# The tail of a two-layer transformer kernel: earlier reads of three DRAM sums, and VectorE on two batches in alternation

## The chip, the cores and the metric

The kernel runs on one core of one Trainium2 chip. The metric is the device time of one execution in microseconds, and the median over several executions is compared. In the profile the engines are PE (TensorE), DVE (VectorE), ACT (ScalarE), POOL (GpSimd) and SP (SyncE, which here issues most of the transfers and computes nothing).

## What is computed

Eight batches of 256 tokens with 256 features go through two layers. Each layer has an attention part and a feed-forward part, each with a normalisation, a scale and shift taken from a condition vector, and a gate row on its result. The part that matters here is the last one, the feed-forward of layer 1. It is a mixture of 16 experts, of which each token takes 6, with a shared expert beside them:

```python
scores = jax.nn.softmax(x @ gate_w.T, axis=-1)
topk_w, topk_ids = lax.top_k(scores, TOP_K)
...
    y = _swiglu(x, w13_e, w2_e)
    return (acc + c_e[:, None] * y, None)
out, _ = lax.scan(body, jnp.zeros_like(x), (w13, w2, combine.T))
out = out + _swiglu(x, sw13, sw2)
```

and at the end of the layer, per batch, `x = x + gb * ffn(h)`, with `gb` one gate row of 256 values.

## The kernel before

Tokens are in tiles of 128 rows (P = 128), two tiles to a batch (TT = 2), eight batches (NB = 8). The residual x stays in SBUF (residual, XA in the code, `xboth(b)` for the two tiles of a batch). The expert stage runs over NT = 111 tiles. Each holds 128 rows gathered for one expert: SyncE loads it, PE multiplies it, ScalarE copies the result to tile_y, and GpSimd adds its rows to their tokens' places in DRAM with an indirect DMA that accumulates (L795).

To keep consecutive adds apart there are three such sums in DRAM (SUMS = 3, ffn_sums in the profile, `acc[h]` in the code). Tile i goes to sum i % 3, and the semaphore `added[h]` counts the adds of sum h. Sum 0 starts as the shared expert's output, the other two as zeros. An add to a sum waits until the one before it to the same sum has landed. The last three adds are those of tiles 108, 109 and 110, to sums 0, 1 and 2.

Then comes the tail. SyncE waits for all three sums (L651), reads them into acc_rows (ACCR, for each batch and sum 128x512 f32, 256 KB) in the order batch 0 sums 0, 1, 2, batch 1 sums 0, 1, 2 and so on (L654), and counts the reads of two batches together in one semaphore `ld_acc[b // 2]`. acc_rows lies in the memory of moe_weights, which the last tile's products still read. VectorE does four instructions for each batch: add sum 1 to sum 0, add sum 2 (L1640), multiply by the gate rows (L1642), add to the residual (L1643). The helper `order` (L154) lets each of the first three count one semaphore and makes VectorE wait for that count before the next instruction. SyncE then stores the batch from the residual to out_x (L658), once it has issued all its reads, and waits for the stores at the end.

The semaphore `down_used` counts PE's tiles whose down-projection, the last group of products of a tile (L2125 to L2129), is done. `ld_tile`, `kept` and `sh_stored` are counters of transfers that ended earlier in the kernel, each in multiples of 16, as a transfer adds 16 when it has landed.

Of the kernel before, what the change touches and what calls it, by code (L numbers as in the profile page):

```python
# [21 lines left out]
ALU = mybir.AluOpType  # L22
# [3 lines left out]
P = 128  # L26
NB = 8
T = 256
D = 256
KC = D // P  # L30
TT = T // P
# [21 lines left out]
NT = PAIRS // P + EXP - 1  # L53
NSH = NB * TT * 2
NTT = NB * TT
SUMS = 3
# [77 lines left out]
def spread(ap, axis, n):  # L134

    shape = list(ap.shape)
    shape[axis] = n
    return ap.to_broadcast(shape)
# [54 lines left out]
def adaln_two_layers(nc, x, consts, routeb, routef, padrows, cT, wmod, wq, wk, wv, wo, w13, w2, wk1, wv1, bcol1, wo1,  # L193
                     bo1, gate, moe, gate_rows, hs, xs, acc, out):
    ctx = ExitStack()
    with ctx:
# [3 lines left out]
        def sem(name):  # L200
            return ctx.enter_context(nc.semaphore(name))
# [5 lines left out]
        def aliased(name, shape, dt=F32):  # L207

            with nc.sbuf_tensor(name, shape, dt) as t:
                return t  # L210

        ident = IDT[:, :]
        GBALL = aliased("gate_rows_all", [P, NB, D])
# [56 lines left out]
        ACCR = aliased("acc_rows", [P, NB, SUMS, TT * D])  # L270
# [5 lines left out]
        def raw_half(n):  # L276

            i = max(i for i, (lo, _) in enumerate(RAWS) if lo <= n)
            return RAW[i][:, n - RAWS[i][0], 1, :]
# [127 lines left out]
        ld_tile = [sem(f"ld_tile{i}") for i in range(4)]  # L407
        ld_acc = [sem(f"ld_acc{i}") for i in range(NB // 2)]
        sh_stored = [sem(f"shared_stored{i}") for i in range(2)]
        kept = [sem(f"rows_kept{i}") for i in range(2)]  # L410
# [10 lines left out]
        def names(layer, which):  # L421
# [5 lines left out]
        G0 = NB * HT  # L427
        s = {n: sem(n) for n in (

            "q_ps", "k_ps", "v_ps", "rope_done", "qk_rot", "qk_high", "qk_split", "v_done", "kst_ps", "kst_done", "qst_ps",  # L430
            "qst_act", "s_ps", "max_done", "nm_split", "nmT_ps", "nmT_done",
            "st_ps", "exp_done", "masked", "pv_ps", "o_done", "oT_ps", "ctx_done", "ctxT_ps", "ctxT_done",
            "wo_ps", "wo_read",

            "gu_ps", "tanh", "hid", "high", "low", "down_used", "ffn0_read",
            "act1", "twice", "hidT_ps", "y1_done",
# [12 lines left out]
        def xboth(b):  # L449
            return XA[:, b * TT:(b + 1) * TT, :]  # L450
# [47 lines left out]
        def late_at(q):  # L498


            n = q - 6
            return LATE_AT + n if 0 <= n < NLATE else None
# [3 lines left out]
        OH_STEPS = {19: (0, 0), 20: (0, 1), 21: (0, 2)}  # L506
        OH_STEPS.update({NSH + n: (1 + n // 3, n % 3) for n in range(18)})

        block = ctx.enter_context(nc.Block())


        @block.sync
        def _(sp):
# [112 lines left out]
            def load_tile(i):  # L626

                row = sp.value_load(TAB[i:i + 1, 0:1], min_val=0, max_val=EXP * REGION)
                if i == 0:
                    for par in range(2):  # L630
                        sp.wait_ge(sent[par], 16 * TT * TOPK * (NB // 2))
                sp.wait_ge(s["xT_ps"], NTT + i - 3)
                if i >= 4:
                    sp.wait_ge(s["weighted"], i - 3)
                u = NTT + i
                sp.dma_start(XT[:, u % 4, :], xs[bass.ds(row, P), :]).then_inc(ld_tile[u % 4], 16)
# [6 lines left out]
            for i in range(4, NT):  # L643
                load_tile(i)
                if i % 8 == 0 and i // 8 - 3 in range(NB):
                    b = i // 8 - 3
                    if b == 0:
                        sp.wait_ge(s["onehot"], (NT + EXP - 1) // EXP)
                    sp.dma_start(GBALL[:, b, :], spread(gate_rows[1, b:b + 1, 1, :], 0, P)).then_inc(gates_stored, 16)
            for h in range(SUMS):  # L650
                sp.wait_ge(added[h], 16 * len(range(h, NT, SUMS)))  # L651
            for b in range(NB):
                for h in range(SUMS):
                    sp.dma_start(ACCR[:, b, h, :].rearrange("p (t d) -> p t d", t=TT),  # L654
                                 acc[h][b * T:(b + 1) * T, :].rearrange("(n p) d -> p n d", p=P)).then_inc(ld_acc[b // 2], 16)
            for b in range(NB):
                sp.wait_ge(s["tail_dve"], b + 1)
                sp.dma_start(out[b * T:(b + 1) * T, :].rearrange("(n p) d -> p n d", p=P), xboth(b)).then_inc(out_stored, 16)  # L658
# [141 lines left out]
        def _(act):  # L800
# [272 lines left out]
            for q in range(-2, NSH + NT + 1):  # L1073
# [17 lines left out]
                if n is not None:  # L1091
                    lot = max(i for i, (lo, _) in enumerate(LOTS) if lo <= n)
                    act.wait_ge(ld_late, 16 * (lot + 1))
                    high_half(n)
# [17 lines left out]
        def _(dve):  # L1112
            order = Order(dve_steps)
# [107 lines left out]
            for h, src, dst in ((1, W2PING, W2RAW), (2, W2RAW, W2PING), (4, W2PING, W2F[:, :, :])):  # L1221
                v = src.rearrange("p (n s h) d -> p n s (h d)", s=2, h=h)
                o = dst.rearrange("p (n s h) d -> p n s (h d)", s=2, h=h)
                dve.tensor_tensor(o[:, :, 0, :], v[:, :, 0, :], v[:, :, 1, :], ALU.add)
                ins = dve.tensor_tensor(o[:, :, 1, :], v[:, :, 0, :], v[:, :, 1, :], ALU.subtract)
# [388 lines left out]
            for q in range(-2, NSH + NT):  # L1614
# [13 lines left out]
                n = late_at(q - 1)  # L1628
# [4 lines left out]
                        low_half(LATE_AT - 1 - LAST_AT.index(q - NSH - back), first=back == 1, last=back == 2)  # L1633

            dve.wait_ge(gates_stored, 16 * (2 + NB))
            for b in range(NB):
                a0 = ACCR[:, b, 0, :]
                dve.wait_ge(ld_acc[b // 2], 32 * SUMS)
                for h in range(1, SUMS):
                    order(dve, dve.tensor_tensor(a0, a0, ACCR[:, b, h, :], ALU.add))  # L1640
                v = a0.rearrange("p (t d) -> p t d", t=TT)
                order(dve, dve.tensor_tensor(v, v, spread(GBALL[:, b:b + 1, :], 1, TT), ALU.mult))  # L1642
                dve.tensor_tensor(xboth(b), xboth(b), v, ALU.add).then_inc(s["tail_dve"], 1)  # L1643


        @block.tensor
# [608 lines left out]
```

## Time and profile before

| what | us |
|---|---|
| median of 3 runs (1012.03 to 1018.79) | 1012.97 |
| the profiled execution's time | 1017.49 |
| its span, first to last instruction | 1015.8 |

The span is what the profile's views count in. The profiled execution is one of its own, 4.5 us above the median of the runs, and 1.7 us of its time lie outside the span. Over the whole span PE is busy for 86%, DVE for 69%, ACT for 47% and POOL for 44%. The granted TensorE clock was 0.92 of full speed on average. The page's slices are 1/40 of the span each, 25.4 us, and each digit is a busy share in tenths. In the timeline a row with "xN" merges N instructions of one form, and its second number is then their time from first to last. In the windows the number in brackets counts instructions.

### The profile page before, as it was taken

What the parts mean: (1) busy time and instruction counts of PE and PEld (TensorE: products, weight loads), DVE (VectorE), ACT (ScalarE), POOL (GpSimd) and SP (SyncE); (2) the same over time, 40 slices, a digit from 0 to 9 for tenths busy, and PEclk for the clock granted to TensorE, in tenths of its full rate; (3) what the DMA queues carried; (4) which work ended last, traced back from release to release, by engine and by line L of the source; (5) the groups of instructions that cost most, each with busy time, mean ns of one, the idle gap of its engine ahead of it and who ended that gap; (6) DMA issues with size and microseconds to landing.
All of it is one profiled execution on the core that took longest, in us unless ns stands there. A gap on an engine that the chain in (4) does not pass through costs nothing. (4 is left out here: it accounts for less than half of the span.)

```text
span 1015.8 us, 20892 instructions
## 1 busy us (share of the span) xinstructions
PE 871.3 (86%) x6418; PEld 699.7 (69%) x6418; DVE 704.2 (69%) x2231; ACT 477.5 (47%) x1259; POOL 444.9 (44%) x478
## 2 busy tenths in 40 slices
PE   0787978989999999999999979887889999999940
PEld 0333755766766767768667659777879999999930
DVE  0574572683885866957858756688878888887828
ACT  0223325326344354273353544465657777776620
POOL 0142204134135454462553454553147777777740
PEclk9965997979999999899899999898989999999975
DMA  9893291550741101111110112782567878888867
GB/s 351 307 331 103 94 298 45 189 198 7 252 149 36 39 28 42 37 30 36 56 40 27 39 37 80 236 256 90 168 146 134 143 142 140 141 143 135 139 126 253
DMA packets 72793, 133.04 MB, mean 131 GB/s; under 512 B 8144, under 2 KB 63056, under 8 KB 71264
## 3 DMA queue, kind: packets, MB, share of 16 engines
q1 hardware_dynamic: 45296, 57.39, 19.0%
q0 software_dynamic: 20592, 28.72, 15.5%
q10 hardware_dynamic: 6800, 45.60, 13.3%
q8 instruction: 57, 0.93, 0.4%
q14 instruction: 48, 0.39, 0.2%
HBM read 96.13 MB, written 77.51 MB: 171 GB/s over the span
## 5 line engine op out<-in xcount | busy, mean ns | idle before, releaser
L795 POOL DMA_INDIRECT ffn_sums<-tile_y,tile_index x111 | 172.5, 1554 | 91.9 <-ACT tile_y L1048 38.8
L2073 PE MATMUL psum<-moe_weights,hT_ffn_high 128*128 (+1 forms) x572 | 130.7, 351 | 7.2 <-DVE hT_ffn_low L1608 6.9
L1285 DVE TENSOR_REDUCE minus_max<-psum 128x2 f32<-128x512 f32 (+1 forms) x192 | 119.1, 682 | 14.5 <-PE psum L1917 7.2
L712 POOL DMA_INDIRECT expert_rows<-token_rows,places x96 | 96.4, 1004 | 51.1 <-issue 25.6
L681 POOL TENSOR_TENSOR hid_low<-hid,hid_high 128x256 fp32r<-128x256 f32 x64 | 47.0, 735 | 145.4 <-ACT hid_high L848 145.3
L2073 PEld LDWEIGHTS psum<-moe_weights,hT_ffn_high 128*128 128x128 f32 x572 | 92.1, 195 | 10.5 <-issue 8.0
L1356 DVE COPY ctx_raw<-psum 128x256 f32<-128x256 f32 x64 | 27.1, 424 | 81.9 <-PE psum L1969 81.6
L1608 DVE TENSOR_TENSOR hT_ffn_low<-psum,hT_ffn_high 128x256 fp32r<-128x256 f32 x127 | 53.8, 424 | 36.9 <-ACT hT_ffn_high L1056 35.9
L1909 PE MATMUL psum<-mask_bf,ident_bf 128*128 128x256 bf16 (+1 forms) x192 | 49.2, 327 | 29.0 <-DVE minus_max L1285 19.7
L2073 PE MATMUL psum<-moe_weights,hT_ffn_low 128*128 (+1 forms) x286 | 70.6, 328 | 0.0
L1019 ACT ACTIVATE hid<-psum 128x176 f32<-128x176 f32 x143 | 45.2, 316 | 45.5 <-PE psum L2073 38.0
L741 POOL TENSOR_SCALAR_AFFINE_SELECT probs<-probs 128x512 f32<-128x512 f32 x64 | 39.8, 644 | 50.9 <-ACT probs L987 34.6
L1669 PE MATMUL psum<-hT_ffn_high,w_high 128*128 128x256 f32 x256 | 60.1, 319 | 2.4 <-ACT hT_ffn_high L835 1.8
L1396 DVE SCALAR_TENSOR_TENSOR hid<-hid,psum 128x176 f32<-128x176 f32 x143 | 47.9, 335 | 17.6 <-ACT hid L1019 10.6
L1033 ACT ACTIVATE hid_high<-psum 128x256 fp32r<-128x256 f32 x143 | 55.1, 386 | 9.3 <-PE psum L2105 8.5
L1048 ACT ACTIVATE tile_y<-psum 128x256 f32<-128x256 f32 x111 | 42.8, 385 | 32.1 <-PE psum L2129 31.6
L1669 PE MATMUL psum<-hT_ffn_high,w_low 128*128 128x256 f32 x256 | 55.2, 300 | 0.0
L1909 PEld LDWEIGHTS psum<-mask_bf,ident_bf 128*128 128x128 bf16 x192 | 17.0, 100 | 55.1 <-DVE minus_max L1285 37.9
L1669 PE MATMUL psum<-hT_ffn_low,w_high 128*128 128x256 f32 x256 | 54.9, 299 | 0.0
L2125 PE MATMUL psum<-moe_weights,hid_high 112*128 (+1 forms) x143 | 54.1, 379 | 0.3 <-DVE hid_low L1413 0.3
L2139 PE MATMUL psum<-ident,tile_rows 128*128 128x128 f32 x254 | 49.8, 278 | 4.7 <-DMA tile_rows<-expert_rows 2.6
L1978 PE MATMUL psum<-q_stack,k_stack 26*128 26x512 f32 x128 | 47.5, 541 | 7.3 <-issue 5.2
(279 smaller groups left out, 2489.5 us busy)
## 6 DMA issues: line engine op xcount, KB each, us to landing
expert_rows<-in_padrows ACTq DMA_DIRECT2D x8, 4608.0 KB, 25.1
tile_rows<-expert_rows SPq DMA_DIRECT2D x111, 144.0 KB
moe_raw<-in_moe SPq DMA_DIRECT2D x6, 1216.0 KB, 6.7
acc_rows<-ffn_sums SPq DMA_DIRECT2D x24, 256.0 KB, 6.3
ffn_sums<-in_padrows ACTq DMA_DIRECT2D x2, 2048.0 KB, 36.6
setup_area<-in_wmod SPq DMA_DIRECT2D x2, 1536.0 KB, 12.6
w_raw<-in_w SPq DMA_DIRECT2D x1, 2048.0 KB, 21.4
setup_area<-in_wo SPq DMA_DIRECT2D x1, 2048.0 KB, 8.8
```

Of the source, the lines that this page charges most:

```text
L712: po.indirect_dma_start(xs[:, :], bass.IndirectOffsetOnAxis(ap=IDX[par][:, tt, k:k + 1], axis=0), HR[:, par, tt, :], None).then_inc(sent[p ...
L795: po.indirect_dma_start(acc[i % SUMS][:, :], bass.IndirectOffsetOnAxis(ap=IX[:, i:i + 1], axis=0), YS[:, i % 4, :], None, compute_op=ALU.a ...
L1033: nc.scalar.activation(HH[q % 3][:, :], BK[h_bank(q)][:, 0:T], ACT.Copy, scale=0.5 if q < NSH else 1.0).then_inc(s["high"], 1)
L1285: dve.tensor_reduce(to, B_MAX[gg].rearrange("p (r t) -> p r t", r=REP if u == 0 else 2), AX.X, ALU.max, negate=True).then_inc(s["max_done" ...
L1396: dve.scalar_tensor_tensor(hid, hid, 1.0, bank[:, 0:INNER], ALU.add, ALU.mult).then_inc(s["act1"], 1)
L1608: dve.tensor_tensor(HFL[:, u % 2, :], BK[a_bank(u)][:, 0:D], HFH[:, u % 2, :].bitcast(F32), ALU.subtract)\
L1669: ins = mm(out, w[wi], m[mi], start=first, stop=last)
L1909: mm(bank, IDB[:, :], spread(mk, 1, heads), start=True, stop=False, skip_group_check=True)
L1978: ins = mm(out, KST[R, c, 0:P], QST[R, c, 2 * chunk:2 * chunk + 2, :], start=True, stop=True)
L2073: ins = mm(out, x(k, xs_), w(k, ws), start=(n == 0), stop=(n == 5), skip_group_check=True)
L2125: mm(out, hi[0:A, 0:P], w(0, 0, A), start=first, stop=False, skip_group_check=True)
L2139: ins = nc.tensor.transpose(BK[a_bank(u)][:, k * P:(k + 1) * P], XT[:, u % 4, k * P:(k + 1) * P], ident)
```

## The change

SyncE no longer waits for all three sums first. It waits for `down_used` of the last tile, since acc_rows overlays the weights. Then it waits for each sum in turn and reads that sum's first half, batches 0 to 3, as soon as it is complete. Batches 4 to 7 follow as before, three reads a batch. There is a count for each batch now. For batches 0 to 3, sums 0 and 1 count in `ld_acc[b]`, and sum 2 in `ld_third[b]`. For batches 4 to 7 all three count in `ld_third[b]`. These are older counters, used again on top of their old counts.

VectorE first adds sum 1 to sum 0 for batches 0 to 3, each when its two reads are in. Then it goes through the batches in pairs. In a pair the instructions of the two batches alternate (third sum, gate, residual), and each waits for the count of its own predecessor, which is the instruction before last. The instructions, 32 in all, and their shapes are the same, and so are the 24 reads and 8 stores.

```diff
+        ld_third = [(ld_tile[i], len(range(i, NTT + NT, 4))) for i in range(4)]
+        ld_third += [(kept[i], NB // 2) for i in range(2)] + [(sh_stored[i], NTT // 2) for i in range(2)]
...
+            def read_sum(h, b, ready):
+
+                sp.dma_start(ACCR[:, b, h, :].rearrange("p (t d) -> p t d", t=TT),
+                             acc[h][b * T:(b + 1) * T, :].rearrange("(n p) d -> p n d", p=P)).then_inc(ready, 16)
+
+            sp.wait_ge(s["down_used"], G0 + NSH + NT)
             for h in range(SUMS):
                 sp.wait_ge(added[h], 16 * len(range(h, NT, SUMS)))
-            for b in range(NB):
+                for b in range(NB // 2):
+                    read_sum(h, b, ld_acc[b] if h + 1 < SUMS else ld_third[b][0])
+            for b in range(NB // 2, NB):
                 for h in range(SUMS):
-                    sp.dma_start(ACCR[:, b, h, :].rearrange("p (t d) -> p t d", t=TT),
-                                 acc[h][b * T:(b + 1) * T, :].rearrange("(n p) d -> p n d", p=P)).then_inc(ld_acc[b // 2], 16)
+                    read_sum(h, b, ld_third[b][0])
...
-            for b in range(NB):
+            def counted(ins):
+
+                order.n += 1
+                ins.then_inc(order.sem, 1)
+                return order.n
+
+            def add_sum(b, h):
+
                 a0 = ACCR[:, b, 0, :]
-                dve.wait_ge(ld_acc[b // 2], 32 * SUMS)
-                for h in range(1, SUMS):
-                    order(dve, dve.tensor_tensor(a0, a0, ACCR[:, b, h, :], ALU.add))
-                v = a0.rearrange("p (t d) -> p t d", t=TT)
-                order(dve, dve.tensor_tensor(v, v, spread(GBALL[:, b:b + 1, :], 1, TT), ALU.mult))
-                dve.tensor_tensor(xboth(b), xboth(b), v, ALU.add).then_inc(s["tail_dve"], 1)
+                return counted(dve.tensor_tensor(a0, a0, ACCR[:, b, h, :], ALU.add))
+
+            def third_in(b):
+
+                ready, loads = ld_third[b]
+                dve.wait_ge(ready, 16 * (loads + (1 if b < NB // 2 else SUMS)))
+
+            two = {}
+            for b in range(NB // 2):
+                dve.wait_ge(ld_acc[b], 32)
+                two[b] = add_sum(b, 1)
+            for b in range(0, NB, 2):
+                pair, three, scaled = (b, b + 1), {}, {}
+                if b >= NB // 2:
+                    for c in pair:
+                        third_in(c)
+                        two[c] = add_sum(c, 1)
+                for c in pair:
+                    third_in(c)
+                    dve.wait_ge(order.sem, two[c])
+                    three[c] = add_sum(c, 2)
+                for c in pair:
+                    v = ACCR[:, c, 0, :].rearrange("p (t d) -> p t d", t=TT)
+                    dve.wait_ge(order.sem, three[c])
+                    scaled[c] = counted(dve.tensor_tensor(v, v, spread(GBALL[:, c:c + 1, :], 1, TT), ALU.mult))
+                for c in pair:
+                    v = ACCR[:, c, 0, :].rearrange("p (t d) -> p t d", t=TT)
+                    dve.wait_ge(order.sem, scaled[c])
+                    dve.tensor_tensor(xboth(c), xboth(c), v, ALU.add).then_inc(s["tail_dve"], 1)
```

## Rows read from the trace of the kernel before

**Rows 1.** The page: the span, and three of its lines of 40 slices.
```profile
span 1015.8 us, 20892 instructions
PE   0787978989999999999999979887889999999940
DVE  0574572683885866957858756688878888887828
DMA  9893291550741101111110112782567878888867
```

**Rows 2.** The chain of waits, 975 to 991: start us, us, what.
```profile
978.57 3.58 DMA ffn_sums<-tile_y,tile_index
...
982.22 0.39 SPq L654
982.61 0.05 issue
982.66 0.46 SPq L654
983.12 0.05 issue
983.17 0.46 SPq L654
...
984.19 0.47 SPq L654
984.66 0.04 issue
984.70 6.05 DMA acc_rows<-ffn_sums
```

**Rows 3.** The timeline of POOL: start us, us, engine, line, what, idle before.
```profile
974.86 1.55 POOL L795 DMA_INDIRECT ffn_sums<-tile_y,tile_index  x1 [0.30 <-DMA ffn_sums<-tile_y,tile_index]
976.71 1.55 POOL L795 DMA_INDIRECT ffn_sums<-tile_y,tile_index  x1 [0.30 <-issue]
978.57 1.55 POOL L795 DMA_INDIRECT ffn_sums<-tile_y,tile_index  x1 [0.30 <-issue]
```

**Rows 4.** The timeline of all engines, 982 to the end.
```profile
990.85 1.42 DVE L1640 TENSOR_TENSOR acc_rows<-acc_rows 128x512 f32<-128x512 f32 x2 [15.32 <-DMA acc_rows<-ffn_sums]
992.30 0.69 DVE L1642 TENSOR_TENSOR acc_rows<-acc_rows,gate_rows_all 128x512 f32<-128x512 f32 x1
993.02 0.69 DVE L1643 TENSOR_TENSOR residual<-residual,acc_rows 128x512 f32<-128x512 f32 x1
993.63 1.41 DVE L1640 TENSOR_TENSOR acc_rows<-acc_rows 128x512 f32<-128x512 f32 x2
...
997.58 15.99 SPq L658 DMA_DIRECT2D out_x<-residual  x8
...
1011.76 0.69 DVE L1642 TENSOR_TENSOR acc_rows<-acc_rows,gate_rows_all 128x512 f32<-128x512 f32 x1
1012.48 0.69 DVE L1643 TENSOR_TENSOR residual<-residual,acc_rows 128x512 f32<-128x512 f32 x1
```

**Rows 5.** Windows: stretch, us, busy of PE, PEld, DVE, ACT, POOL, clock, DMA share, GB/s.
```profile
976.75:978.25 1.50, 0.00 (x0) 0.00 (x0) 0.00 (x0) 0.24 (x1) 1.50 (x1) 1.00 0.75 87
978.50:980.25 1.75, 0.00 (x0) 0.00 (x0) 0.00 (x0) 0.00 (x0) 1.55 (x1) 0.50 0.70 75
980.25:982.00 1.75, 0.00 (x0) 0.00 (x0) 0.00 (x0) 0.00 (x0) 0.00 (x0) 0.50 0.62 75
983.25:990.00 6.75, 0.00 (x0) 0.00 (x0) 0.00 (x0) 0.00 (x0) 0.00 (x0) 0.50 0.91 279
990.00:1002.00 12.00, 0.00 (x0) 0.00 (x0) 10.74 (x17) 0.00 (x0) 0.00 (x0) 0.50 1.09 350
```

**Rows 6.** The timeline of PE: the last product of the last tile.
```profile
976.29 0.28 PE L2129 MATMUL psum<-moe_weights,hid_low 128*128 x1
```

**Rows 7.** The tile acc_rows: its transfers.
```profile
L654 SPq DMA_DIRECT2D acc_rows<-ffn_sums x24: 386/543/1044, 982.2 to 997.0; - x24
DMA to landing us min/median/max: 2.8/6.3/7.2
```

## The prediction

> **What bounds the kernel now.** I read the page first, for the shares. Its slices say that PE is busy for seven to nine tenths almost everywhere, but that the last two slices differ: PE falls to 4 and then 0, while DVE has 2 and 8 and DMA 6 and 7 [rows 1]. The change lies wholly in those slices, so what PE does before them is of interest only for where it ends. Next the chain of waits over the end of the span, which gives the order. GpSimd's last add into DRAM is issued at 978.57 and lands 3.58 later, at 982.15. Then SyncE issues reads about every 0.5 us, the sixth read has landed at 990.75, and from there it is VectorE alone [rows 2, 3]. The timeline of VectorE and SyncE shows the rest. 32 instructions of 128x512 f32 run from 990.85 to 1013.17 (1012.48 + 0.69), that is 22.3 us or 0.70 us each, with nothing between them. Then one store takes 2.6 us to the end of the span [rows 4]. So the tail is 982.15 to 1015.8, 33.6 us: 8.7 us of reading before VectorE can begin, 22.3 us of VectorE, 2.6 us of store.
>
> Is the reading a bound too? Yes, nearly. The window from 990 to 1002 moves 350 GB/s with all queues busy, while the first stretch, 983.25 to 990, moves 279 [rows 5]. One read is 262,144 bytes, so 0.75 us each in the steady stretch. Twenty-four take 18 us at least, against VectorE's 22.3.
>
> **The change, part by part.**
>
> *Earlier reads.* Before, SyncE waits for all three sums, although they are complete one after another. GpSimd issues the last three adds at 974.86, 976.71 and 978.57, 1.85 us apart [rows 3]. Each moves its bytes in a burst of its own about 1.9 us behind the issue: 75 GB/s over 1.75 us and 87 over 1.5 are both 131 KB, one add in each of three windows [rows 5]. The last lands 3.58 after its issue, so I put the others at 978.44 and 980.29. The first new read is issued at 978.44 + 0.07 = 978.51 rather than 982.22: 3.7 us earlier. Four reads of sum 0 go out by 980.5 at the 0.51 us pitch of [rows 2], four of sum 1 by 982.5, and sum 2 is then complete already, so SyncE does not stand still.
>
> The new wait on down_used, which protects the weights under acc_rows, is met when the last product ends, near 976.6 [rows 6]. It is covered by 1.9 us of waiting for the add. Nothing stands behind it on SyncE but the reads.
>
> *When they land.* Before, the sixth read landed 8.53 us after the first was issued (982.22 to 990.75). I keep that slow start, so the sixth lands at 987.0, and later ones follow at 0.75: the ninth (sum 2, batch 0) at 989.3, the tenth (sum 2, batch 1) at 990.0, the 12th at 991.5, the 18th at 996.0, the 24th at 1000.5. The new order runs beside the last two adds. Each add keeps the DMA engines at a share of 0.62 to 0.70 over 1.75 us, so 1.1 to 1.2 us of all of them [rows 5]. The first burst lies mostly before the first read's packets (they begin 1.0 us after the issue), the second wholly among them. I add 1.2 us: tenth at 991.2, 18th at 997.2, 24th at 1001.7. The bounds are 0 (absorbed in the slow start, where the share was 0.91 and not 1) and 2.3.
>
> *VectorE: what it can do early.* Before, it starts at 990.85. Now sum 1 is added to sum 0 for four batches as reads 5 to 8 land, all before the ninth (2.8 us of work, hidden in the waiting). Then the third sum of batch 0. So at 991.2, when the tenth read lands, five of 32 instructions are done: 3.5 us. Against that, the chain from here on starts 0.35 us later than VectorE did before (990.85): most of the 3.7 us goes into having ten reads landed where six were enough.
>
> *VectorE: alternation.* No instruction now waits for the one just before it. What that is worth has a row. Where a wait on the previous instruction stands between two, the starts are 0.72 apart (993.02 after 992.30). Where none stands, as between the last instruction of a batch and the first of the next, they are 0.61 apart (993.63 after 993.02) with the same 0.69 busy [rows 4]. The wait costs 0.03, and 0.08 of the next start is overlapped. I take 0.61 for all, since the wait is on the instruction before last, which ends 0.5 us before the start in question.
>
> The Trainium skill speaks against this gain. Its page VectorE: DVE Perf Modes, section Terms, says that a pipeline flush follows every operation and the next cannot issue until the pipe is empty. By that rule the alternation would save nothing and the sum below would come out 2.2 to 2.9 us smaller, 2.8 to 2.1 instead of 5.0. The rows have an overlap of 0.08, so I weigh it as a rival and don't build on it.
>
> *The sum.* From 991.2, 27 instructions are left (1 + 4 for the first pair, 6 for the second, 8 and 8). 26 x 0.61 + 0.69 = 16.6 gives 1007.8. Are the reads there in time? The third pair begins near 998.5 and needs the 18th read (997.2); the fourth begins near 1003 and needs the 24th (1001.7). Yes, by 1.3 us each. The output stores wait until SyncE has issued all reads, as before, and six of them drain before 1007. The last store took 2.6 us alone. Now batch 6's goes out only 0.6 us ahead of it, so I add 0.4: 1010.8. Against the profiled span of 1015.8 that is 5.0 us less: 3.5 for five instructions done early, 2.2 for the alternation (26 x 0.085), less 0.35 for the later point and 0.4 for the store. The profiled execution took 1017.5 and would become 1012.5; the median of the runs shown, 4.5 below it, becomes 1013.0 - 5.0 = 1008.0.
>
> *Ends of the unknown costs.* Pitch: 0.72 instead of 0.61 costs 2.9 us. Reads: if all land at 0.75 from the first on (which landed 2.8 after its issue [rows 7]) and the adds cost nothing, the tenth lands at 978.5 + 2.8 + 9 x 0.75 = 988.1, a further 3.1 us gained. Adds at 2.3: 1.1 lost.
>
> **The rivals.**
>
> *Early reads are quick.* The slow start was 279 GB/s against 350, and a start spread over the adds may hide it. For: nothing in the profile says why the start was slow. Against: the same tensors are read in the same way. Gain 8.1, 1004.9. VectorE would then be bound by itself from 988.
>
> *Alternation is worth nothing.* The 0.61 was seen only between batches, and the next pair always waits on a semaphore that has just risen. For: 24 of 31 pitches before are 0.72. Against: the other seven, the unwaited ones, are 0.61. At 0.69 to 0.72 the gain is 2.1 to 2.8, so 1010.5.
>
> *The adds are delayed by the reads.* The ninth read needs sum 2 complete. Even if the last add had to queue behind all eight reads (8 x 0.75 after 980.5, so 986.5), the ninth would be issued at 986.6 and land 2.8 later at 989.4, when I have it at 990.5 with the adds counted, and nothing is lost; the delay decides only from 5.5 us on. At 8 us late the ninth lands at 993.0 and the tenth at 993.6, the gain is 2.6 and the time 1010.4.
>
> *Slower.* Each VectorE instruction in the tail now carries up to three waits and a count. 40 waits stand there where there were 32. Each costs little in the rows (0.03 behind an end), but if the sequencer met them one after another with the engine idle, the pitch would rise above 0.72. From 21.6 / 27 = 0.80 us an instruction the change loses; at 0.85 it is 1.4 us slower, 1014.4. Against: the before rows have an unwaited start under a wait that was long met, at 0.61, so met waits are passed while the engine is busy.
>
> *It does not do what it says.* If sums 0 and 1 in fact land only with sum 2, the reads start as before, with no add beside them: the sixth lands at 990.75, the tenth 4 x 0.75 later at 993.8, and 993.8 + 16.6 + 3.0 = 1013.4, 2.4 us less, so 1010.6. Against it stand the three separate bursts [rows 5].
>
> **How the numbers follow.** Forecast (gain 3.5 to 6.5): 0.55. Quick early reads: 0.15. Alternation worth nothing: 0.15. Delayed adds or sums that land together: 0.10. Slower: 0.05. The likeliest gives 1008.0. Its neighbours give 1004.9 and 1010.4 to 1010.6. The three runs before spread over 6.8 us, so I widen by 1 at either end: 1004 to 1012.5. One per cent is 10.1 us, about what a measurement of this kernel can tell from no change. No case reaches it: the whole tail after the last add is 33.6 us, and 18 of it are reads. So within 1%: 0.93; faster 0.04; slower 0.03.
>
> **What would show each step.** The first read issued near 978.5, four and four without a stop, sum 2's at 982.5 or a little after. VectorE: four single instructions near 986 to 989, then starts 0.61 apart from 991.2 on, the last ending near 1007.8; DMA at 350 GB/s until 1002. If the sums' adds last longer than 3.58 from their issue, the reads slow them. If starts stay 0.69 or more apart, the alternation is nothing. If VectorE stands still between pairs, the reads are the bound and the slow start was larger than I took it. The forecast is wrong if the tenth read lands more than 3 us from 991.2.

## The result

| | us |
|---|---|
| changed kernel, median of 8 runs (1004.80 to 1012.88) | 1008.63 |
| kernel before, median of 8 runs (1012.03 to 1020.93) | 1015.45 |
| ratio of the two | 0.9933, 95% interval 0.9906 to 0.9960 |
| span of the profiled execution, before and changed | 1015.8 and 1011.1 |

The changed kernel is 0.67% faster, 6.8 us of 1015.45, with an interval of 4.1 to 9.5 us. Both kernels repeat no better than within several microseconds, and with five more runs the median of before rose from 1012.97 to 1015.45. That the forecast of 1008.0 lies so close to 1008.63 is luck: it took off 1.8 us too little, from a median that was 2.5 us too low. What it really said was 5.0 us less, against a measured 6.8.

The chain of waits of the changed kernel, from the last add into DRAM on (start us, us, what):

```profile
979.58 6.83 DMA ffn_sums<-tile_y,tile_index
...
986.42 0.36 SPq L655
...
986.82 5.21 DMA acc_rows<-ffn_sums
...
992.05 0.69 DVE acc_rows L1655
992.75 1.20 DVE acc_rows L1679 x2
...
1007.20 0.60 DVE residual L1683
1007.80 0.60 DVEq L196
```

and the timelines of GpSimd, SyncE and VectorE:

```profile
975.87 1.55 POOL L805 DMA_INDIRECT ffn_sums<-tile_y,tile_index  x1 [0.30 <-DMA ffn_sums<-tile_y,tile_index]
977.73 1.55 POOL L805 DMA_INDIRECT ffn_sums<-tile_y,tile_index  x1 [0.30 <-issue]
979.58 1.55 POOL L805 DMA_INDIRECT ffn_sums<-tile_y,tile_index  x1 [0.30 <-issue]
...
979.73 16.41 SPq L655 DMA_DIRECT2D acc_rows<-ffn_sums  x24
988.39 4.36 DVE L1655 TENSOR_TENSOR acc_rows<-acc_rows 128x512 f32<-128x512 f32 x6 [11.85 <-DMA acc_rows<-ffn_sums]
992.66 1.29 DVE L1679 TENSOR_TENSOR acc_rows<-acc_rows,gate_rows_all 128x512 f32<-128x512 f32 x2
...
995.07 1.29 DVE L1655 TENSOR_TENSOR acc_rows<-acc_rows 128x512 f32<-128x512 f32 x2
...
998.68 2.49 DVE L1655 TENSOR_TENSOR acc_rows<-acc_rows 128x512 f32<-128x512 f32 x4
...
1003.50 2.50 DVE L1655 TENSOR_TENSOR acc_rows<-acc_rows 128x512 f32<-128x512 f32 x4
1005.90 1.29 DVE L1679 TENSOR_TENSOR acc_rows<-acc_rows,gate_rows_all 128x512 f32<-128x512 f32 x2
1007.11 1.30 DVE L1683 TENSOR_TENSOR residual<-residual,acc_rows 128x512 f32<-128x512 f32 x2
```

Three things are to be seen beside [rows 2 to 4]. SyncE's first read is issued at 979.73, which is 0.15 us after GpSimd issues the last add; before it was 3.65 us after. The last add itself lands 6.83 us after its issue and no longer 3.58. From 992.05 on VectorE's instructions start every 0.60 us: 1.20 for two in the chain, and the last instruction starts at 1007.71 (1007.11 + 0.60), 26 starts and 15.66 us later. It ends at 1008.40, and 2.7 us of store remain.

**How the tail is measured from here on.** The last add was issued at 978.57 in the profile of before and at 979.58 in this one, so the 980 us that the change doesn't touch differ by 1.0 us by themselves. Over all the profiles they differ by 12. I therefore count the tail from GpSimd's issue of the last add to the end of the span. It was 1015.8 - 978.57 = 37.2 us before and 1011.1 - 979.58 = 31.5 us here, a gain of 5.7.

Windows of the changed kernel (columns as in [rows 5]):

```profile
979.75:986.00 6.25, 0.00 (x0) 0.00 (x0) 0.00 (x0) 0.00 (x0) 1.37 (x1) 0.50 0.96 219
986.00:990.00 4.00, 0.00 (x0) 0.00 (x0) 1.55 (x3) 0.00 (x0) 0.00 (x0) 0.50 1.07 357
990.00:1002.00 12.00, 0.00 (x0) 0.00 (x0) 11.83 (x20) 0.00 (x0) 0.00 (x0) 0.50 1.09 353
```

While adds and reads overlap, the DMA engines are busy for 0.96 of the time and move 219 GB/s. Part of that low rate is the slow start that the reads have by themselves: before, with no add beside them, their first 6.75 us had 0.91 and 279 GB/s [rows 5]. Afterwards they move 353 to 357, about the 350 of before.

### The profile page after: what moved, and what is told of

Same layout as the page of the kernel before. It is cut to its first block and busy times, and to the rows that moved or that the text cites. A ratio compares the mean times of both kernels' runs of the same rounds, so it can differ in the third digit from the quotient of the medians.

```text
span 1011.1 us, 20900 instructions
## 1 busy us (share of the span) xinstructions
PE 872.0 (86%) x6418; PEld 699.0 (69%) x6418; DVE 702.5 (69%) x2231; ACT 476.8 (47%) x1259; POOL 445.0 (44%) x478
```

## The experiments

### The two unchanged kernels again

Three profiles say how far the tail repeats. The first is of the kernel before.

> The kernel before, unchanged, for a second profile of its tail. All theories: 37.2 us from the issue of the last add to the end of the span, within 0.5 us, as VectorE's 22.3 us and the store's 2.6 repeat and only the landing of the sixth read can move; the last add lands 3.6 to 3.8 us after its issue.

```profile
974.48 3.58 DMA ffn_sums<-tile_y,tile_index
...
978.14 0.39 SPq L655
```

```profile
985.82 1.42 DVE L1641 TENSOR_TENSOR acc_rows<-acc_rows 128x512 f32<-128x512 f32 x2 [14.38 <-DMA acc_rows<-ffn_sums]
```

(The chain of waits, and a row of VectorE's timeline.) Span 1010.7, so a tail of 36.2 us, 1.0 below the first. The last add lands after 3.58 us as before. The sixth read lands earlier, 7.7 us after the first was issued and not 8.6 (985.82 - 978.14 against 990.85 - 982.22, each to VectorE's start), and this is why VectorE starts earlier. I had allowed only 0.5 us for that.

> The changed kernel once more, unchanged, to see how far its tail repeats from one execution to another. All theories: the tail from the issue of the last add to the end of the span is 31.5 us within about 1 us, the last add lands 5.5 to 7 us after its issue, the tenth read 11 to 12.5 us after it, and the starts of VectorE's last 27 instructions are 0.602 apart.

> The changed kernel, unchanged, as the measure for the next one on the same chip. All theories: tail 30.5 to 31.5 us, the last add lands 5.5 to 6.8 us after its issue.

| kernel | span | last add: issue, landing after it | tail |
|---|---|---|---|
| before | 1015.8 | 978.57, 3.58 | 37.2 |
| before, again | 1010.7 | 974.48, 3.58 | 36.2 |
| changed | 1011.1 | 979.58, 6.83 | 31.5 |
| changed, again (c1) | 1006.2 | 975.75, 6.26 | 30.5 |
| changed, again (c2) | 1012.1 | 980.70, 6.63 | 31.4 |

The times of the runs gave ratios to before of 0.9939 (0.9911 to 0.9966, c1) and 0.9960 (0.9930 to 0.9989, c2). The tails give 36.7 - 31.1 = 5.6 us, each mean being good to about half a microsecond. That is 0.55%, and it lies in all three intervals. Both repeats of the changed kernel came out as expected.

### The early reads without the alternation

Batch by batch, with a wait for the instruction just before (k1):

```diff
-                for c in pair:
-                    third_in(c)
-                    dve.wait_ge(order.sem, two[c])
-                    three[c] = add_sum(c, 2)
-                for c in pair:
...
+            for b in range(NB):
+                third_in(b)
...
+                step_(dve.tensor_tensor(a0, a0, ACCR[:, b, 2, :], ALU.add))
+                v = a0.rearrange("p (t d) -> p t d", t=TT)
+                step_(dve.tensor_tensor(v, v, spread(GBALL[:, b:b + 1, :], 1, TT), ALU.mult))
+                dve.tensor_tensor(xboth(b), xboth(b), v, ALU.add).then_inc(s["tail_dve"], 1)
```

> The early reads alone: SyncE as in the changed kernel, VectorE batch by batch with a wait on its own last instruction as before (the four early additions stay). The tail is measured from the issue of GpSimd's last add to the end of the span: 37.2 us before, 31.5 us in the changed kernel. Theory (the alternation shortens the pitch from 0.695 to 0.602 us): ninth read at 11.7 after that issue as in the changed kernel, then 28 instructions at 0.695 = 19.5, and 2.6 for the store, so a tail of 33.8 us. Rival (the alternation is worth nothing, the reads alone set the end): 31.5 us again.

The tail is 1003.9 - 971.36 = 32.5 us and lies between the two theories. VectorE's timeline tells why:

```profile
981.93 0.69 DVE L1674 TENSOR_TENSOR acc_rows<-acc_rows 128x512 f32<-128x512 f32 x1
982.66 0.69 DVE L1676 TENSOR_TENSOR acc_rows<-acc_rows,gate_rows_all 128x512 f32<-128x512 f32 x1
983.38 0.69 DVE L1677 TENSOR_TENSOR residual<-residual,acc_rows 128x512 f32<-128x512 f32 x1
983.99 0.68 DVE L1674 TENSOR_TENSOR acc_rows<-acc_rows 128x512 f32<-128x512 f32 x1
...
1000.66 0.69 DVE L1677 TENSOR_TENSOR residual<-residual,acc_rows 128x512 f32<-128x512 f32 x1
```

The 28 instructions from the ninth read on take 1001.35 - 981.93 = 19.4 us, as the theory said (19.5). In the changed kernel the same 28 take 1008.40 - 991.30 = 17.1. So the alternation is worth 2.3 us, and what made this tail short is the ninth read. It landed 10.5 us after the last add's issue here, and 11.7 in the changed kernel's first profile. In c1 it landed at 10.5 too, and against c1's tail of 30.5 the alternation is worth 2.1. The rival, that it is worth nothing, falls. The ratio of the times, 0.9976 (0.9955 to 0.9996), goes the same way but could not have settled it.

### The alternation without the early reads

SyncE waits for all three sums before its first read (k2):

```diff
             for h in range(SUMS):
                 sp.wait_ge(added[h], 16 * len(range(h, NT, SUMS)))
+            for h in range(SUMS):
                 for b in range(NB // 2):
                     read_sum(h, b, ld_acc[b] if h + 1 < SUMS else ld_third[b][0])
```

> The alternation and the new read order alone: SyncE waits for all three sums before its first read. Theory (the early start brings the reads about 3 us forward, less what the overlap with the adds costs): the last add lands 3.6 after its issue again and not 6.8, the tenth read lands at 3.6 + 10.7 = 14.3, 27 instructions at 0.602 follow, a tail of 33.4 us. Rival (the adds and the reads only take each other's time, and starting early gains nothing): 31.5 us again.

```profile
972.61 3.71 DMA ffn_sums<-tile_y,tile_index
...
976.41 0.39 SPq L655
...
980.94 6.13 DMA acc_rows<-ffn_sums
...
987.09 0.69 DVE acc_rows L1656
```

The tail is 1006.2 - 972.61 = 33.6 us (33.4 expected), the last add lands after 3.71 us, the tenth read after 14.5. So starting the reads early is worth 33.6 - 31.1 = 2.5 us, although SyncE starts 3.65 us earlier (0.15 after the last add's issue and not 3.80): a third of it goes into the overlap with the adds. The ratio of the times was 0.9980 (0.9951 to 1.0010).

The two halves, each alone, bring 36.7 - 32.5 = 4.2 and 36.7 - 33.6 = 3.1 us. Together they bring 5.6 and not 7.3. Both contain the new order, in which VectorE adds sum 1 for four batches while it would otherwise wait. The order alone was not run. An estimate from the run just shown: at 0.695 us a start in place of 0.602, its 26 starts would take 2.4 us more, so the tail would be 36.0 us and the order would be worth about 0.7. With 2.5 for the early reads and 2.3 for the alternation that makes 5.5, near the 5.6.

### Why does the last add land later?

Three runs vary what is in flight beside it. First, half the reads (k3): the early reads are made for batches 0 and 1 only (`NB // 2` becomes 2 in the read loop, in `third_in` and in VectorE's loops).

> Only batches 0 and 1 are read early (four reads beside the adds and not eight). Theory (the adds share the DMA engines with the reads in flight, so fewer reads delay them less, and the DMA engines' order suits VectorE better): the last add lands about 5 us after its issue, VectorE starts its unbroken chain about 4 us earlier but then waits for the reads of batches 3, 5 and 7, and the tail is 29.2 us. Rival (the delay of the last add is a fixed price of any overlap, 6.8 us): SyncE and the DMA engines stand idle before the fifth read, tail 31 us or more.

The chain of waits has its last add:

```profile
970.40 5.35 DMA ffn_sums<-tile_y,tile_index
```

Then other data. Of the eight early reads of sums 0 and 1, the first four (k4), and in another kernel all eight (k7), read rows_kept (the edit of the second is shown):

```diff
-                             acc[h][b * T:(b + 1) * T, :].rearrange("(n p) d -> p n d", p=P)).then_inc(ready, 16)
+                             (hs if h + 1 < SUMS and b < NB // 2 else acc[h])[b * T:(b + 1) * T, :].rearrange("(n p) d -> p n d", p=P)).then_inc(ready, 16)
```

> The first four reads, those of sum 0 for batches 0 to 3, read as many bytes of another DRAM tensor of the same shape (rows_kept), which nothing writes at that time; the output of these batches is so computed from other data. Theory (the adds are slowed by sharing the DMA engines): the last add lands 6.8 us after its issue as in the changed kernel, tail 31.5 us. Rival (reading the sums beside the adds is what slows them, for instance as they lie close in DRAM): it lands at most 5 us after its issue, with the tail about the same, since the reads in flight cover the wait.

> All eight reads that stand ahead of the third sum's (sums 0 and 1, batches 0 to 3) read rows_kept instead of the sums; the output of these batches is so computed from other data. Theory (the adds are slowed by any reads in flight, by sharing the DMA engines): the last add lands 5.2 to 6.8 us after its issue, as where the sums are read. Rival (it is reading the sums that slows it): about 3.7 us, as where no read runs beside it.

The chains of waits, first with four such reads, then with eight:

```profile
972.65 6.23 DMA ffn_sums<-tile_y,tile_index
```

```profile
982.54 5.44 DMA ffn_sums<-tile_y,tile_index
987.99 0.36 SPq L655
```

The last add took 6.23 us beside four reads of the other tensor and four of sum 1, and 5.44 beside eight of the other tensor. Beside eight reads of the sums it took 6.83, 6.26 and 6.63 in the changed kernel, 5.77 in the kernel without the alternation and 5.52 and 6.27 in two shown below (k5, without the multiplications, and k6, with some of them on GpSimd), and without any 3.58, 3.58 and 3.71. Reading the sums is therefore not what slows it: with no early read of the sums in flight it is still 1.7 to 1.9 us slower than beside no read at all. What is left is the traffic itself. That its amount matters is not shown, for 5.35 beside four reads is only 0.09 below the least of those beside eight. The tails of the two other-tensor runs, 30.8 and 30.3, are about those of the changed kernel.

The trace's packets show where the time goes. In the kernel before, the last add's 146 packets ran between 1.5 and 3.2 us after its issue. In the changed kernel one packet of its queue ran between 1.5 and 3.0 us, and the other 144 from 3.0 to 6.5 us, in between those of the reads. So the bulk of the add starts about 1.5 us later and then takes about twice as long.

The tail with two early batches was 1001.8 - 970.40 = 31.4 us, where I expected 29.2. The rival's "31 us or more" is right, though not its reason, a fixed delay of 6.8. VectorE did start its chain some 3 us earlier, but twice it ran out of data, as its timeline shows:

```profile
982.88 0.69 DVE L1656 TENSOR_TENSOR acc_rows<-acc_rows 128x512 f32<-128x512 f32 x1 [0.57 <-DMA acc_rows<-ffn_sums]
985.14 1.89 DVE L1656 TENSOR_TENSOR acc_rows<-acc_rows 128x512 f32<-128x512 f32 x3 [1.57 <-DMA acc_rows<-ffn_sums]
```

The first of these waits is for batch 2, the second for batch 3. Also, only two additions of sum 1 had been done ahead and not four. And with four reads in flight the fifth read, held until the last add's landing, landed 1.4 us after the fourth, where 0.75 is the steady distance. The ratio of the times was 0.9939 (0.9915 to 0.9963), the same as c1's. So two batches read early are about as good as four, as far as one profile tells.

### Can an earlier first read still gain?

The last four tiles' adds go to sums 0, 1, 2, 1 and not 2, 0, 1, 2, so sum 0 is complete one add earlier (k8):

```diff
+def sum_of(i):
+
+    return {NT - 4: 0, NT - 3: 1, NT - 2: 2, NT - 1: 1}.get(i, i % SUMS)
...
-            for h in range(SUMS):
-                sp.wait_ge(added[h], 16 * len(range(h, NT, SUMS)))
+            for h in (0, 2, 1):
+                sp.wait_ge(added[h], 16 * sum(sum_of(i) == h for i in range(NT)))
```

> The changed kernel with the last four tiles' adds going to sums 0, 1, 2, 1 and not 2, 0, 1, 2, so that sum 0 is complete one add (1.85 us) earlier; SyncE reads it then, then sum 2, then sum 1. Theory (the tenth read's landing sets VectorE's last 27 instructions, and it moves with the first read): the first read is issued near 1.7 us ahead of the last add's issue, the tenth lands 1 to 1.7 us earlier than in the changed kernel, tail 29.0 to 30.0 us, though that is too little to show in the times of the runs. Rival (the adds and the reads only take each other's time; the last add lands still later, beyond 7.5 us, and its four reads wait): tail 30.5 us or more.

GpSimd's timeline, SyncE's, and the chain of waits behind them:

```profile
968.59 1.55 POOL L815 DMA_INDIRECT ffn_sums<-tile_y,tile_index  x1 [0.30 <-issue]
971.08 1.55 POOL L815 DMA_INDIRECT ffn_sums<-tile_y,tile_index  x1 [0.95 <-DMA ffn_sums<-tile_y,tile_index]
...
968.64 17.38 SPq L665 DMA_DIRECT2D acc_rows<-ffn_sums  x24
```

```profile
968.59 6.14 DMA ffn_sums<-tile_y,tile_index
...
974.74 0.36 SPq L665
```

The first read goes out early indeed, at 968.64 and so 2.4 us ahead of the last add's issue. But now the add before the last lands 6.14 us after its issue, and the fifth read waits for it until 974.74. The four reads in flight don't cover that: the fifth landed 1.96 us after the fourth, where 0.75 is the steady distance, and the second window shows the DMA engines at 0.70.

```profile
970.60:975.00 4.40, 0.00 (x0) 0.00 (x0) 0.00 (x0) 0.00 (x0) 1.55 (x1) 0.62 0.99 261
975.00:977.00 2.00, 0.00 (x0) 0.00 (x0) 0.00 (x0) 0.00 (x0) 0.00 (x0) 0.50 0.70 167
```

By the measure of the expectation this tail is 1001.1 - 971.08 = 30.0 us, at the edge of the theory's 29.0 to 30.0 and below the rival's 30.5. But that measure flatters this kernel. Its last add went out 3.0 us after the end of PE's last product, where the changed kernel's went out 2.0 after it; 0.65 of that is because it now waits for another add to its own sum (idle 0.95 and not 0.30). So I count this tail from the end of PE's last product instead, a measure chosen after the run. The last products, here and in the changed kernel:

```profile
967.81 0.28 PE L2179 MATMUL psum<-moe_weights,hid_low 128*128 x1
```

```profile
977.30 0.28 PE L2169 MATMUL psum<-moe_weights,hid_low 128*128 x1
```

It is 1001.1 - 968.1 = 33.0 us, where the changed kernel and its repeats have 33.5, 32.4 and 33.4. No gain of a microsecond is there. Neither theory is right as written: the early start gains nothing for the kernel, but the two late adds took 6.1 and 5.1 us and not over 7.5. The times agree, 0.9962 (0.9932 to 0.9991) against 0.9960 for the changed kernel on the same chip.

### What bounds the tail now?

The eight multiplications by the gate rows are left out, so the output lacks them (k5).

> The changed kernel with the eight multiplications by the gate rows left out, so that its output lacks them. It asks what bounds the tail now. Theory (VectorE, with the reads close behind it): the tail falls by less than eight instructions' 4.8 us, since the last pair then waits for the 24th read, which lands 22.9 after the issue of the last add; from there five instructions, 3.1 us, and a store of 2.7 make 28.7 us. Rival (VectorE alone bounds it): 31.5 - 4.8 = 26.7 us. Rival (the reads alone bound it already): 31.5 us again.

```profile
992.25 0.69 DVE L1655 TENSOR_TENSOR acc_rows<-acc_rows 128x512 f32<-128x512 f32 x1
994.05 1.90 DVE L1655 TENSOR_TENSOR acc_rows<-acc_rows 128x512 f32<-128x512 f32 x3 [1.12 <-DMA acc_rows<-ffn_sums]
995.87 1.29 DVE L1679 TENSOR_TENSOR residual<-residual,acc_rows 128x512 f32<-128x512 f32 x2
997.07 0.69 DVE L1655 TENSOR_TENSOR acc_rows<-acc_rows 128x512 f32<-128x512 f32 x1
998.49 1.90 DVE L1655 TENSOR_TENSOR acc_rows<-acc_rows 128x512 f32<-128x512 f32 x3 [0.73 <-DMA acc_rows<-ffn_sums]
```

(VectorE's timeline.) The tail is 1004.3 - 976.80 = 27.5 us, 3.6 below the changed kernel's mean and 3.0 below c1, whose reads were as quick. VectorE now waits for the reads of batches 5 and 7, 1.12 and 0.73 us, as the first theory said. The last pair begins at 998.49, when the last read is in, and from there it is 3.1 us of VectorE and 2.7 of store. Expected were 28.7, and the difference is the last read, which landed 21.7 us after the last add's issue and not 22.9. So VectorE bounds the tail, but with the reads only 3 us behind. In this order of instructions, relief of VectorE before the last read lands is worth about that much at most.

### Relief by GpSimd

The multiplications of batches 2 to 6 go to GpSimd, and VectorE's order leaves it time (k6).

```diff
+            for n, c in enumerate(ON_POOL):
+                v = ACCR[:, c, 0, :].rearrange("p (t d) -> p t d", t=TT)
+                po.wait_ge(third_done, n + 1)
+                po.tensor_tensor(v, v, spread(GBALL[:, c:c + 1, :], 1, TT), ALU.mult).then_inc(pool_gated, 1)
```

> The changed kernel with the multiplications of batches 2 to 6 moved to GpSimd, which is idle by then, and VectorE's instructions put in an order that gives GpSimd time. Theory: five instructions fewer on VectorE are 3.0 us, of which 1.4 go into waiting for the reads of batches 5 and 7, so the tail is 29.9 us against 31.5. Rival (GpSimd and VectorE slow each other when both compute): VectorE's instructions last clearly longer than 0.69 us beside GpSimd's, and nothing is gained, 31.5 us or more.

```profile
996.84 1.77 DVE L1663 TENSOR_TENSOR acc_rows<-acc_rows 128x512 f32<-128x512 f32 x1 [1.12 <-DMA acc_rows<-ffn_sums]
999.29 1.64 POOL L814 TENSOR_TENSOR acc_rows<-acc_rows,gate_rows_all 128x512 f32<-128x512 f32 x1 [1.23 <-DVE acc_rows L1682]
999.74 1.74 DVE L1682 TENSOR_TENSOR acc_rows<-acc_rows 128x512 f32<-128x512 f32 x1
1001.40 0.68 DVE L1704 TENSOR_TENSOR residual<-residual,acc_rows 128x512 f32<-128x512 f32 x1
```

These are rows of the timeline of GpSimd and VectorE. The rival is right. The tail is 1013.3 - 979.27 = 34.0 us, 3 longer than the changed kernel's. Four of VectorE's instructions last 1.74 to 1.77 us and not 0.69. Each begins inside one of GpSimd's and ends 0.55 us after it (GpSimd's ends at 1000.93, VectorE's at 1001.48): one is held until the other is done. GpSimd's own lasted 1.26 us where VectorE stood idle at its start, and 1.64 to 2.17 where it began inside one of VectorE's. Four times 1.06 us lost is 4.2, against 3.0 saved by the five instructions moved. Another 1.1 us is a wait for the reads of batch 5 (996.84), and 0.6 is a longer end, 3.3 us from VectorE's last instruction to the end of the span and not 2.7; together 5.9, so 2.9 more than the 3.0 saved. The Trainium skill states the contention on its page SBUF — State Buffer, section Who interferes with whom: a VectorE instruction with two inputs in SBUF contends with a GpSimd instruction that reads SBUF, and the second to come is blocked whole. The trace agrees, with 0.69 us become 1.74. The ratio of the times was 0.9976 (0.9955 to 0.9996).

## Why the prediction was right

The terms are compared by their distance from the issue of the last add, 978.57 in the forecast's frame and 979.58 in the changed kernel's profile.

| step of the prediction | forecast | measured |
|---|---|---|
| first read, from the last add's issue | -0.1 | +0.15 |
| landing of the last add | 3.6 | 6.8 (6.3, 6.6 repeated) |
| landing of the tenth read | 12.6 | 12.45 (11.3, 12.3 repeated) |
| instructions done by then, hidden | 5 | 5 |
| start to start behind it | 0.61 | 0.602 |
| end of the last instruction to end of span | 3.0 | 2.7 |
| gain | 5.0 | 5.7 in this pair of profiles, 5.6 in the means |

**Right, and tested.** VectorE's 27 last instructions follow without a gap, the reads of batches 5 and 7 being there in time. The margin was 0.6 and 1.1 us where I had 1.3 each: the third pair began at 998.68 with the 18th read in at 998.06, the fourth at 1003.50 with the 24th in at 1002.43. In fact it is 0.6 more in both, which I overlooked: a pair's first instruction needs only its own batch's reads, and the 18th and the 24th are needed by its second. The value of the alternation, 2.2 forecast, is 2.3 at equal ends of the reads (k1). The rule of the flush that I cited from the Trainium skill's page VectorE: DVE Perf Modes, section Terms, by which it would have been worth nothing, is at odds with the trace here: each of 26 starts lies about 0.09 us before the end of the instruction ahead (0.69 - 0.60).

**Right, though the step that led there failed.** I put the last add's landing at 3.6 us and let the reads alone pay for the overlap. The add pays too, 3.25 us, and it then holds up the ninth read: SyncE issues that at 986.42, about 2.6 us later than its pitch of 0.51 would have it. The condition of the rival "the adds are delayed by the reads" thus came true. It cost nothing, for the reason given there: the eight reads in flight kept the DMA engines busy (0.96, then 1.07), the ninth landed 0.75 us after the eighth as in the steady stretch, and by my estimate the delay would have had to reach 5.5 us. The run in which only four reads were in flight at the first held read (k8) shows the other side: an add that took 6.14 us left the engines at 0.70, and the gain of the earlier start was gone.

**Sized a little wrong.** The tenth read's landing was made of two terms, and the first was too large. I took 11.5 us from the first issue to the tenth landing without adds, built on the sixth read's 8.53, which did not repeat (7.7 in the second profile of before). The new read order without adds beside it shows 10.7 (k2, 987.07 - 976.41). With adds the three profiles have 12.3, 11.2 and 12.1 us, so the overlap's price on the reads is 1.6, 0.5 and 1.4 us, 1.2 on average and as forecast. The landing of 12.6 after the last add's issue was thus 0.6 too late against the mean of 12.0, and its nearness to the first profile's 12.45 is partly luck. The store's extra 0.4 us was 0.1. The gain of 5.7 is 0.7 above the forecast by the store's 0.3, by the later start of VectorE's chain, 0.2 where I had 0.35, and by the alternation, 2.5 (26 starts of 0.602 against before's mean of 0.698), where I had 2.2.

**The chances.** Within 1% had 0.93, and the three ratios measured are 0.9933, 0.9939 and 0.9960. The rival of the quick early reads (gain 8.1) did not occur: its tenth read would have landed 9.5 us after the last add's issue, and the earliest of three did so after 11.3. The slower case, a pitch above 0.80, is excluded by 0.602, with up to three waits before each instruction. The case that the sums land together is excluded by the first read's issue.

What stays open is why the last add's packets wait and stretch so much beside reads, whatever these read: it lands 1.5 to 3.3 us later, when its own work is about 1.1 us of all DMA engines. Open is also why the first six reads are slower than the rest even with no add beside them.

## What to carry to other kernels

When several results become ready one after another, reading each as it is ready pays here as far as enough transfers are in flight to cover the one that is delayed by them: eight 256 KB reads covered a delay of 3.3 us, and four did not quite cover 1.8 (k3) nor 2.6 (k8). Where an engine runs short dependent instructions, two independent chains in alternation save the wait and the gap at each start, here 0.09 us of 0.69 an instruction, so it takes a few dozen of them to matter. Part of such a change's gain can come from neither edit but from the order both need, here an estimated 0.7 of 5.6 us: ask what the bound engine can do with data that are already there.

## What the hardware showed beyond the forecast

- An accumulating add of 128 rows of 1 KB into DRAM lands 3.6 to 3.7 us after its issue when no read is in flight, and 5.1 to 6.8 us after it beside 256 KB reads, of the same or of other data.
- While such adds and reads overlap, the DMA engines are busy for 0.96 of the time but move 219 GB/s; with reads alone they are 0.91 and 279 GB/s in the first 6.75 us and 1.07 and 357 later.
- A VectorE addition of two SBUF operands and a GpSimd multiplication don't run side by side: 0.69 us became 1.74, and 1.26 us became 2.17.
- The 970 to 980 us ahead of the tail vary more than the change is worth. The last add was issued between 970.4 and 982.5 in profiles of the same PE instructions, and the mean granted clock went with it loosely: 0.933 of full speed at 970.4, 0.925 at 982.5, 0.921 at 978.6. An effect in the tail is better read there than in the times of the runs.
